# The q, k, v scratch tensor in blocks of 96 channels, with four stores in place of one

### What is the reference?

```python
z = groupnorm(x)
qkv = conv1x1(z, w_qkv)                              # 768 channels, 49 positions per image
agg = conv1x1(depthwise5x5(qkv, w_dw), w_pw)         # groups of 16 channels
qkv = concat([qkv, agg])                             # 16 heads of the first, 16 of the second
q, k, v = split(qkv); q = relu(q); k = relu(k); v = concat([v, ones])
out = einsum(einsum(v, k), q); out = out[:-1] / (out[-1:] + 1e-15)
x = x + batchnorm(conv1x1(out, w_proj))
```

### What was edited?

The scratch tensor is ordered partition, block of 96 channels, pair of pairs, channel, 2. A load of a part then reads, on each partition, 8 pairs of pairs of one block that lie side by side. A store of 384 channels touches four blocks and is split into four, one for each block, each of which reads 96 of the 384 channels of `raw`. The waits for the stores count four times as far.

```diff
@@ a_raw
-                wait(a, raw_st[e], 16 * (g // UN))
+                wait(a, raw_st[e], 16 * (QKV // QB_CH) * (g // UN))
@@ sp_store_raw
-            sp.dma_start(qt[h][:, w0:w0 + UN // 2, QKV * e:QKV * e + QKV, :], raw[:, e, :, :, :]).then_inc(raw_st[e], 16)
+            per = QKV // QB_CH
+            for k in range(per):
+                sp.dma_start(qt[h][:, per * e + k, w0:w0 + UN // 2, :, :],
+                             raw[:, e, :, QB_CH * k:QB_CH * k + QB_CH, :]).then_inc(raw_st[e], 16)
@@ sp_load_qd
-                    sp.wait_ge(raw_st[e], 16 * (chunks // 2) * (h + 1))
+                    sp.wait_ge(raw_st[e], 16 * (QKV // QB_CH) * (chunks // 2) * (h + 1))
-            sp.dma_start(qd[:, w0:w1, :, :], qt[h][:, w0:w1, QB_CH * qb:QB_CH * qb + QB_CH, :]).then_inc(qd_in, 16)
+            sp.dma_start(qd[:, w0:w1, :, :], qt[h][:, qb, w0:w1, :, :]).then_inc(qd_in, 16)
@@ sp_load_agg
-                    sp.wait_ge(raw_st[e], 16 * chunks)
+                    sp.wait_ge(raw_st[e], 16 * (QKV // QB_CH) * chunks)
@@ program
-    qt = nc.dram_tensor("qkv_scratch", (2, PR, NP // 2, 3 * C, 2), f32, kind="Internal").ap()
+    qt = nc.dram_tensor("qkv_scratch", (2, PR, 3 * C // QB_CH, NP // 2, QB_CH, 2), f32, kind="Internal").ap()
```

### What did one profiled run look like?

One profiled execution on the slowest core, in us unless ns is written; L12 is line 12 of the kernel. 1 busy time (PEld: TensorE's weight loads), 2 busy tenths in 40 slices (PEclk: granted clock), 3 DMA queues, 4 the chain that ended last, 5 costly groups with the idle time before them and its releaser, 6 DMA issues. The chain is left out here.

```text
span 1943.9 us, 46502 instructions
## 1 busy us (share of the span) xinstructions
PE 1711.1 (88%) x17932; PEld 1160.2 (60%) x17932; DVE 1261.2 (65%) x2759; ACT 972.4 (50%) x2581; POOL 312.0 (16%) x429
## 2 busy tenths in 40 slices
PE   1699999999999999999888888998998549999998
PEld 1355555555655556556666666666666337777776
DVE  4677777777566555654234344678778659999994
ACT  0354545445545454545334444455455226776775
POOL 1000000001111111100211211000000025555553
PEclk9899999999999999999889899999999759999998
DMA  3122222226566576646989898556454031221211
GB/s 108 42 67 84 84 84 84 84 84 184 169 186 206 172 222 196 200 128 192 250 220 273 240 250 238 167 138 158 121 140 117 34 144 36 98 72 68 77 43 51
DMA packets 208824, 267.73 MB, mean 138 GB/s; under 512 B 110872, under 2 KB 162208, under 8 KB 208608
## 3 DMA queue, kind: packets, MB, share of 16 engines
q1 hardware_dynamic: 198208, 225.95, 40.4%
q10 hardware_dynamic: 10240, 38.54, 6.2%
q0 software_dynamic: 160, 0.26, 0.1%
HBM read 149.11 MB, written 115.61 MB: 136 GB/s over the span
## 5 line engine op out<-in xcount | busy, mean ns | idle before, releaser
L500 DVE TENSOR_TENSOR vk<-p_vk,mask_vo 128x512 f32<-128x512 f32 x256 | 176.5, 689 | 458.9 <-PE p_vk L393 458.9
L835 POOL COPY q<-qd 98x768 f32<-98x768 f32 x128 | 111.7, 911 | 1055.9 <-DMA qd<-qkv_scratch 799.3
L427 PE MATMUL p_dw<-tw,q 98*64 98x98 f32 x3072 | 194.2, 262 | 71.2 <-ACT agg_out L695 44.2
L668 ACT ACTIVATE half_b<-p_qkv 98x384 f32<-98x384 f32 x256 | 134.0, 523 | 239.4 <-PE p_qkv L352 231.1
L695 ACT ACTIVATE agg_out<-p_dw 128x294 f32<-128x294 f32 x256 | 106.6, 417 | 240.1 <-PE p_dw L427 214.7
L427 PEld LDWEIGHTS p_dw<-tw,q 98*64 98x64 f32 x3072 | 144.8, 140 | 133.9 <-issue 54.9
L453 PE MATMUL p_g<-o,w_proj 128*128 128x392 f32 x512 | 201.9, 518 | 3.4 <-DVE var L556 2.9
L352 PE MATMUL p_qkv<-w_qkv,half_a 128*98 128x384 f32 x512 | 191.8, 498 | 6.7 <-DVE half_a L572 6.7
L352 PE MATMUL p_qkv<-w_qkv,z_odd 128*98 128x384 f32 x512 | 190.3, 494 | 1.8 <-DVE z_odd L572 1.8
L405 PE MATMUL p_out<-vk,qr 128*49 128x136 f32 x2048 | 170.5, 287 | 8.1 <-DVE oN L515 5.0
L712 ACT ACTIVATE o<-p_turn 128x196 f32<-128x196 f32 x256 | 85.2, 333 | 166.4 <-PE p_turn L414 165.5
(11 more groups left out here) (214 smaller groups left out, 3108.8 us busy)
## 6 DMA issues: line engine op xcount, KB each, us to landing
qkv_scratch<-half_b SPq DMA_DIRECT2D x32, 1176.0 KB
qd<-qkv_scratch SPq DMA_DIRECT2D x64, 588.0 KB
agg_scratch<-agg_out ACTq DMA_DIRECT2D x128, 294.0 KB, 5.7
tw<-in_w_toep SPq DMA_DIRECT2D x256, 110.2 KB
half_a<-agg_scratch SPq DMA_DIRECT2D x48, 392.0 KB, 6.6
half_b<-agg_scratch SPq DMA_DIRECT2D x48, 392.0 KB, 6.7
half_a<-in_x SPq DMA_DIRECT2D x16, 784.0 KB, 4.7
x_scratch<-xb SPq DMA_DIRECT2D x16, 784.0 KB, 3.9
```

The source lines that it names most:

```text
L427: mm = pe.matmul(p_dw[NP * cp:NP * cp + NP, PR * s:PR * s + PR], q2[:, U % Q2, DB_CH * cp + 3 * (f % DB_FILLS) + s, :, :].rearrange("r w q ...
L500: v.tensor_tensor(dst[:, :, 0:128].rearrange("p k (c n) -> p k c n", c=HC), src[:, :, 0:2 * D].unsqueeze(2).to_broadcast([128, 4, HC, 2 * D]),
L668: a.activation(raw[:, e, g % 4, :, r], p_qkv[r][0:PR, 0:QKV], ACT.Copy).then_inc(raw_ev, 1)
L835: g.tensor_copy(q2[:, U % Q2, DB_CH * cp:DB_CH * cp + DB_CH, :, :].rearrange("r n w q -> r w n q"), qd[:, :, at:at + DB_CH, :]).then_inc(q ...
```

### How long did it take before?

| what | value |
|---|---|
| measured time | 1945.72 us (1944.32 to 1945.93, 3 runs) |
| profiled execution | 1945.68 us, span 1943.9 us |
| TensorE busy | 1711.1 us, 88% of the span |
| VectorE, ScalarE, GpSimd busy | 1261.2, 972.4, 312.0 us |
| DMA | 208,824 packets, 267.73 MB, mean 138 GB/s |
| of these under 512 B, under 2 KB | 110,872, 162,208 |
| granted TensorE clock, mean | 0.955 |

### Faster or slower?

The edit hardly moved the run time (-0.44%).

The changed kernel takes 1936.04 us (median of 6 runs, 1934.14 to 1942.5), the kernel before 1945.51 us (6 runs, 1942.57 to 1950.6): ratio 0.9956, 95% interval 0.9936 to 0.9976, 9.5 us faster. The profiled executions have spans of 1934.2 and 1943.9 us.

What follows compares the result with a forecast made beforehand. TensorE sets the pace, held up by DMA from 940 to 1200 us: some 21 us excess idle plus up to 19 us lost clock, at most 40, of which some 23 us return. Predicted 1923 us, range 1902 to 1944.

Steps and rivals of the forecast that it cites:

- which half acts: From 940 to 1200 us, with DMA engines 93% busy, TensorE is held up; at most 40 us to regain.
- the stores lie off the path: The split stores lose about as much DMA time as the loads gain, but mostly before 910 us, where DMA has room.
- The way to a loss that it named: Before 910 us, stores' fourfold runs and 96 more issues hold up taps and x; about 1955 us; slower given 0.06.
- the DMA time of a load: A load costs 45 engine-us and would cost 29; second 32 loads save 32 to 34 us of 242 us DMA work.
- the lost clock coming back: From 940 to 1200 us, a clock of 0.91 on 216 us of TensorE work costs up to 19 us, partly regained.
- excess idle time: From 940 to 1200 us, some 21 us of TensorE idle beyond the 23 us at the later stretch's rate.
- half to two thirds of both: Share of the 40 us of excess idle and lost clock expected back from 940 to 1200 us, some 23 us.
- all three waits: From 940 to 1200 us, all DMA: TensorE for taps 15.7 us, for gathered q 5.7; ScalarE for agg stores 24.7.

### Why was the prediction right in its direction and too large?

**The main cause of the gain.** TensorE hardly waits for taps (the weights of the depthwise matmuls) any more: 15.7 us before, 1.0 us after, in the second stretch of depthwise fills, which shrank from 296.8 to 286.8 us with the same 3201 matmuls. Those 10.0 us are the gain (1945.51 to 1936.04 us, ratio 0.9956, interval 0.9936 to 0.9976): of the 14.7 us of tap waits, 4.0 went into longer waits for evictions. Taps were late because four loads of q, k and v in a row stood ahead of them in SyncE's queue. The kernel before with the same four loads issued one by one between the taps, no run of bytes changed, has 0.6 us of tap waits and takes 0.9917 of the time before; with a fifth tap slot, 0 us and also 0.9917. The cheaper loads cure this only at the changed kernel's pace: with a third buffer for agg_out TensorE waits 8.7 us for evictions in place of 28.9, but 20.2 us for taps again.

**Right: which half acts, and that the stores lie off the path.** The forecast put the gain on the loads of the second half and gave the split stores no cost in time. With the loads of the change alone (whole stores, which leave the data in another order) the kernel took 0.9943 of the time before (0.9919 to 0.9968), with the split stores alone 1.001 (0.9992 to 1.0029). The way to a loss that it named, the fourfold runs of the stores holding up taps and x before 910 us, did not come true.

**Mis-sized: the DMA time of a load.** The forecast took 58 ns for a run of 768 B and so 16 engine-us (the time of one of the 16 DMA engines) less for a load, 32 to 34 us of DMA time for the second half. With the loads alone all 64 loads together saved 592 engine-us, 9.3 each; between the kernel with the split stores alone and the changed kernel they saved 7.1 each. For 32 loads over 16 engines that is 14 to 18.5 us. In the traces before and after, from 0.91 x 296.8 to 0.87 x 286.8 us, the stretch lost about 20 us of DMA time. The stores were put at about as much as the loads, 16 engine-us for every load; by the same two ways they cost 237 to 375 engine-us in all, against 454 to 592 that the loads saved.

**The step that failed: the lost clock coming back.** The forecast counted 21 us of excess idle time and up to 19 us of lost clock in the busy stretch, and expected half to two thirds of both, 23 us, a share that it worked out from no row. Of the idle time that is 10 to 14 us, and 11.9 came: 45.0 us before, 33.1 after. Of the clock it is 9 to 13 us, and nothing came that the traces can tell: its mean in the stretch, as a share of the upper of its levels of 1.2 and 2.4 GHz, is 0.91 before and after, and TensorE's busy time went from 251.8 to 253.7 us. With the stores alone split and the loads of before it was 256.3 us at 0.89, so a return of a few us could hide in the scatter, but not 9 to 13. In the piece around 990 us TensorE stalled 3.77 us for taps before, and 3.71 us for an eviction after; behind both, twelve matmuls took 1.25 us in place of 0.73. The Trainium skill, TensorE: Matmul & The Clock Gate, Part 1: The HAM clock gate, says that the throttled clock is the default and that activity releases it. By that rule a stall can cost more than its own length, and the matmuls behind these two agree; behind the eviction stall of 2.04 us in the same piece before, twelve took 0.73 us.

**Wrong beneath it: that all three waits would shrink with the DMA load.** The forecast read 93% busy DMA engines as what held TensorE up, through its waits for taps and for q and ScalarE's wait for stores of agg. With a fifth tap slot and every run as before, the same bytes moved in 275.8 us at a share of 0.95, so throughput was not what made the stretch 296.8 us. Single late transfers made these waits, and the change acted on one of the three kinds. TensorE's wait for taps fell by 14.7 us and that for q from 5.7 to 4.3 us, but its wait for ScalarE's evictions rose from 24.9 to 28.9, as ScalarE waited 26.8 us for stores of agg in place of 24.7. That the sum of idle time still came out as forecast, 11.9 us of 10 to 14, is luck.

**What the long loads cost.** With a fifth tap slot the changed kernel takes 0.9951 of the time before (0.9933 to 0.997), the kernel before 0.9917 (0.9884 to 0.9949); the stretch is 284.0 against 275.8 us, of which 3.9 us are idle time and the rest busy time at a lower clock, 0.92 against 0.94. The intervals overlap, and 4.5 us of busy time differ elsewhere without a known cause, so this loss is likely rather than shown. In the three kernels with two buffers for agg_out and four long loads in a row, ScalarE waits 26.8 to 29.5 us for stores of agg; in the four with loads in short runs 22.8 to 24.7. Issued one by one between the taps, the same long loads give 0.9889 (0.9846 to 0.9933), the best of all, with TensorE's longest stall for an eviction at 2.4 us in place of 3.7 to 4.5, though ScalarE's wait still sums to 27.0. So issuing the four long loads in a row costs the changed kernel more than the change itself gains, 0.9956 against 0.9889 with intervals that just do not overlap (the first is 0.9936 to 0.9976). How much of the 0.9889 is owed to the new layout stays open, as the short loads in the same order give 0.9917 (0.9891 to 0.9943). The Trainium skill, DMA: Bandwidth & Descriptors, section Queues, rings and completion order, says that a DMA engine changes from one queue to another only when it has drained a packet of several descriptors. By that rule longer runs in SyncE's queue could keep ScalarE's stores waiting longer; the waits above go that way, but no run here shows when an engine changes queues.

**Open.** What sets the clock of the stretch is not settled: with a third buffer for agg_out in the changed kernel it rose to 0.94 and the time fell to 0.9907 of before, at 33.2 us of idle time and with stalls for taps of up to 5.6 us. It also differs by run: the six runs of the changed kernel go from 1934.14 us at a mean clock of 0.958 to 1942.5 us at 0.951. Whether taps came sooner because the engines finish the loads sooner or because SyncE issues them sooner (391 ns against 611 at the median) was not separated.

### What carries over to other kernels?

A busy share of 0.9 on the DMA engines is no proof that their throughput binds: look which single transfer is late and what stands ahead of it in its queue, for an extra slot or another order may cure it without moving a byte less. Forecast a gain wait by wait, check what each wait hides behind it, and do not count on a lower clock coming back while another long stall can take the place of the one removed. Large loads that several small, urgent transfers must pass are better spread among these than issued in a row, as both orders of loads showed here (0.9917 with short runs, 0.9889 in place of 0.9956 with long ones).

### What did the runs show of the hardware?

Runs of 6,144 B in place of 768 B saved 7.1 to 9.3 engine-us on a load of 588 KB in this traffic, and splitting a store of 392 runs of 3,072 B into 1,568 of 768 B cost 7.4 to 11.7 engine-us on 1,176 KB, each taken from two pairs of traces; the split stores also made 1,344 packets more than their runs (38,976 in place of 37,632). The same loads in fewer packets, four in a row, did not help the other queue's slowest transfers: with two buffers for agg_out, ScalarE's stores of agg landed in the stretch after at most 11.3 to 11.6 us in the three kernels with long runs, and 9.9 to 10.4 in the four with short ones, though the medians were no longer (5.7 to 5.9 against 5.8 to 6.4). And less idle time did not mean a higher clock: 45.0 to 33.1 us at 0.91 both times, while the changed kernel with a third buffer for agg_out, at 33.2 us idle, had 0.94 and 8.5 us less busy time in the stretch.
